# Five row-moving DMAs a tile, the triples' third piece on both halves of TensorE's columns, and nine picked fields

**Profiler page.** The page is one execution under the profiler, slowest core; times in us unless marked ns, Lnnn a source line. Parts: engine busy times, 40 slices in busy tenths (PEclk is TensorE's granted clock), DMA queues, the critical chain, the costliest instruction groups (busy, mean ns, idle before and its releaser), DMA issues.

```text
span 563.8 us, 21872 instructions
## 1 busy us (share of the span) xinstructions
PE 459.0 (81%) x9121; PEld 419.0 (74%) x9121; DVE 340.6 (60%) x1514; ACT 324.4 (58%) x868; POOL 297.6 (53%) x295
## 2 busy tenths in 40 slices
PE   3946526928998989989989999998979997987647
PEld 2636525827987888978888888888969996987646
DVE  7868698550786666666664747684865676640000
ACT  2844536342465667756767575766666774687312
POOL 6877877777777777777777777774000000000000
PEclk9995766957899999989998999999999997999788
DMA  8500000311110211011101111111010000000000
GB/s 332 170 15 15 10 14 13 116 34 20 36 20 18 40 19 39 21 39 20 38 19 38 19 38 21 40 19 34 9 26 7 26 8 9 7 6 8 7 5 1
DMA packets 23875, 19.42 MB, mean 34 GB/s; under 512 B 10721, under 2 KB 22401, under 8 KB 23649
## 3 DMA queue, kind: packets, MB, share of 16 engines
q1 hardware_dynamic: 13824, 11.82, 6.8%
q0 software_dynamic: 9216, 4.74, 4.9%
q10 hardware_dynamic: 736, 1.47, 0.8%
HBM read 16.00 MB, written 0.04 MB: 28 GB/s over the span
## 4 chain that ended last, share of the span: by engine, by line
PE 47%; SPq 19%; ACT 18%; issue 6%; POOL 3%; DMA 3%; DVE 3%; DVEq 0%; ACTq 0%
PE ps_t L904 24%; SPq L377 19%; ACT tt L730 16%; PE ps_z L933 11%; PE ps_s L917 4%; POOL gathered L416 3%; DMA tt<-tt 2%; PE ps L967 2%; PE ps_z L943 1%; PE ps L957 1%; ACT w2t L769 1%; PE ps L958 1%; DVE prod L619 1%; DVE prod L625 1%; PE ps L974 1%
## 5 line engine op out<-in xcount | busy, mean ns | idle before, releaser
L416 POOL DMA_INDIRECT gathered<-in_tbl,idx_all x288 | 296.8, 1031 | 90.3 <-issue 87.5
L730 ACT ACTIVATE tt<-ps_t 32x96 f32<-32x96 f32 (+6 forms) x592 | 228.4, 386 | 145.0 <-PE ps_t L904 125.3
L933 PE MATMUL ps_z<-tt,cw 128*128 128x128 f32 x928 | 128.9, 300 | 33.4 <-DMA tt<-tt 32.6
L933 PEld LDWEIGHTS ps_z<-tt,cw 128*128 128x128 f32 x928 | 121.1, 212 | 39.5 <-DMA tt<-tt 35.2
L567 DVE TENSOR_REDUCE gathered<-ps_s 128x128 f32<-128x384 f32 x32 | 17.8, 557 | 146.1 <-PE ps_s L917 110.5
L904 PE MATMUL ps_t<-w2t,prod 64*64 64x64 f32 x3072 | 80.2, 234 | 25.9 <-ACT tt L730 11.5
L904 PE MATMUL ps_t<-bd,prod 64*64 64x64 f32 x3072 | 81.4, 237 | 24.1 <-ACT tt L730 14.7
L904 PEld LDWEIGHTS ps_t<-bd,prod 64*64 64x64 f32 x3072 | 73.0, 141 | 33.0 <-issue 16.8
L904 PEld LDWEIGHTS ps_t<-w2t,prod 64*64 64x64 f32 x3072 | 71.6, 139 | 34.2 <-ACT tt L730 11.5
L619 DVE TENSOR_TENSOR prod<-et,ps_e 128x16 f32<-128x16 f32 (+3 forms) x832 | 94.4, 190 | 0.0
L625 DVE TENSOR_TENSOR prod<-et,ps_e 128x256 f32<-128x256 f32 (+4 forms) x224 | 80.7, 418 | 1.1
(11 more groups left out here) (114 smaller groups left out, 301.6 us busy)
## 6 DMA issues: line engine op xcount, KB each, us to landing
gathered<-in_tbl,idx_all POOLq DMA_INDIRECT x288
ids_b<-hot_ids SPq DMA_DIRECT2D x14, 256.0 KB
late<-tt SPq DMA_DIRECT2D x208, 4.5 KB
tt<-tt SPq DMA_DIRECT2D x208, 2.0 KB
w2t<-in_w2t SPq DMA_DIRECT2D x2, 832.0 KB, 12.9
tt<-in_hot SPq DMA_DIRECT2D x1, 1280.0 KB, 13.1
late<-tt SPq DMA_DIRECT2D x80, 0.5 KB
late<-in_wt ACTq DMA_DIRECT2D x2, 512.0 KB
```

The lines of the kernel that those rows point to most:

```text
L416: pool.indirect_dma_start(out=gathered[:, b, f * DIM:(f + 1) * DIM], out_offset=None, in_=tables[f], in_offset=bass.IndirectOffsetOnAxis(a ...
L730: return nc.scalar.activation(dst, src, ACT.Copy)
L933: nc.tensor.matmul(z2_ps, cw[:, c, :], tt[p][:, pieces[c][1], :], start=(i == 0), stop=(i == N_PIECES - 1))
```

**Old kernel.**

- Time, median of 3 runs: 567.65 us (561.66 to 576.43)
- Profiled execution's own time: 565.78 us
- Its span: 563.8 us
- Granted TensorE clock, mean: 0.915 of full speed
- TensorE busy (weight loads apart): 459.0 us, 81% of the span
- VectorE, ScalarE, GpSimd busy: 340.6, 324.4, 297.6 us
- The chain that ended last: TensorE 47%, SyncE's queue 19%, ScalarE 18%

**Task.**

```python
e = stack([tbl_f[ids[:, f]] for f in range(26)], axis=1)      # 2048 x 26 x 32
x1 = einsum('bik,bjk,hij->bhk', e, e, W1) + b1                # 128 maps
x2 = einsum('bik,bjk,hij->bhk', x1, e, W2) + b2
z = concatenate([x1, x2], axis=1).sum(axis=-1)                # 2048 x 256
h = maximum(concatenate([z, dense_ctx], axis=1) @ W_top1 + b_top1, 0)
h = maximum(h @ W_top2 + b_top2, 0)
y = h @ W_top3
```

**Modification.** Three things change. First, the moves of one tile are merged into five DMAs: where one DMA moved the rows of one field, one now moves those of all fields, and the rows of two weight tables are put into the matching order on the host. Second, TensorE's triples are issued for two samples at a time; the third piece of the even samples goes to the first half of the array's columns (as it did for all samples), that of the odd samples to the second half, and its PSUM buffer holds half a tile, so that it has its own pair of semaphores. ScalarE copies the first two pieces after each group and the third after each half; in the program of a turn the dense layers and the parts of z2 stand in other places between the groups. Third, field 14 becomes a ninth picked field, with one gather less in each tile; two small buffers for the ids move into memory of prod.

```diff
-HOT = [16, 17, 20, 23, 24, 25, 2, 10]
+HOT = [14, 16, 17, 20, 23, 24, 25, 2, 10]
...
-HOT_CHUNKS_OF = [10, 10, 10, 10, 10, 10, 8, 8]
-ROUNDS = [range(0, 4), range(4, 8)]
+HOT_CHUNKS_OF = [10, 10, 10, 10, 10, 10, 10, 8, 8]
+ROUNDS = [range(0, 5), range(5, 9)]
...
+PARTS_OF = [GROUPS, 2]
...
-ARRAYS = [(0, 0), (0, 1), (1, 0), (2, 0), (2, 1), (1, 1)]
+TURN = [(0, 0), (1, 0), (2, 0), (1, 1), (0, 1), (2, 1)]
...
-MOVES = 2 * HALF + NLONE + 2
+MOVES = 5
...
-                sp.wait_ge(t_copied, GROUPS * (t + 1))
+                for n in range(2):
+                    sp.wait_ge(t_copied[n], PARTS_OF[n] * (t + 1))
                 wait(sp, z_done, t - 1)
-                moved = [(gx[p][b * E_LOW:(b + 1) * E_LOW, :], tt[p][0:E_LOW, S_E + b, :]) for b in range(HALF)]
-                moved += [(tt[p][PIECE + b * E_HIGH:PIECE + (b + 1) * E_HIGH, SLOT_ONE[1], :],
-                           tt[p][E_AT:PIECE, S_0 + 1 + b, :]) for b in range(HALF)]
-                moved += [(gx[p][HALF * E_LOW + j:HALF * E_LOW + j + 1, :],
-                           tt[p][ONE_X:ONE_X + 1, S_E + HALF + j, :]) for j in range(NLONE)]
+                moved = [(gx[p][0:E_LOW * HALF, :], tt[p][0:E_LOW, S_E:S_E + HALF, :]),
+                         (tt[p][PIECE:ONE_B_ROWS, SLOT_ONE[1], :], tt[p][E_AT:PIECE, S_0 + 1:S_0 + 1 + HALF, :]),
+                         (gx[p][E_LOW * HALF:GX_ROWS, :], tt[p][ONE_X:ONE_X + 1, S_E + HALF:S_E + HALF + NLONE, :])]
...
-            def triples_out(t, g):
-                p = t % 2
+            def copy_triples(t, n, row, rows, at, s0, c0, count, samples):
+                return copy(
+                    tt[t % 2][at:at + rows, s0:s0 + count, :].rearrange("p s (q r) -> p s q r", q=QUADS)[:, :, :, samples],
+                    ps_t[n][row:row + rows, :, :].rearrange("p q (r s) -> p s q r", s=COLS)[:, c0:c0 + count, :, :])
+            def first_two_out(t, g):
                 if g == 0:
                     wait(act, z_done, t - 1)
-                act.wait_ge(t_done, GROUPS * t + g + 1)
+                act.wait_ge(t_done[0], PARTS_OF[0] * t + g + 1)
                 samples = slice(g * GR, (g + 1) * GR)
                 own = U0 - OWN_FIRST
+                for row, rows, at, s0, c0, count in [
+                        (0, P, 0, S_0, C_ONE, HALF + 1), (PIECE, PIECE, PIECE, S_1, 0, HALF),
+                        (0, BLOCK, 2 * BLOCK, S_OWN, own, OWN_SLOTS),
+                        (0, BLOCK, 3 * BLOCK, S_OWN, own + OWN_SLOTS, OWN_SLOTS),
+                        (BLOCK, BLOCK, BLOCK, S_E, C_LONE, NLONE)]:
+                    last = copy_triples(t, 0, row, rows, at, s0, c0, count, samples)
+                last.then_inc(t_copied[0], 1)
+            def third_out(t, h):
+                act.wait_ge(t_done[1], PARTS_OF[1] * t + h + 1)
+                own = C_B + U0 - OWN_FIRST
                 kept = KEPT_AT[1] // BLOCK * BLOCK
-                parts = [(0, 0, P, 0, S_0, C_ONE, HALF + 1), (0, PIECE, PIECE, PIECE, S_1, 0, HALF),
-                         (1, 0, PIECE, 0, S_1, 0, HALF + 1),
-                         (0, 0, BLOCK, 2 * BLOCK, S_OWN, own, OWN_SLOTS),
-                         (0, 0, BLOCK, 3 * BLOCK, S_OWN, own + OWN_SLOTS, OWN_SLOTS),
-                         (1, kept, BLOCK, 0, S_OWN, C_B + own, OWN_SLOTS),
-                         (1, kept, BLOCK, BLOCK, S_OWN, C_B + own + OWN_SLOTS, OWN_SLOTS),
-                         (1, 0, BLOCK, 0, S_E, C_B, HALF + NLONE), (0, BLOCK, BLOCK, BLOCK, S_E, C_LONE, NLONE)]
-                for n, row, rows, at, s0, c0, count in parts:
-                    last = copy(
-                        tt[p][at:at + rows, s0:s0 + count, :].rearrange("p s (q r) -> p s q r", q=QUADS)[:, :, :, samples],
-                        ps_t[n][row:row + rows, :, :].rearrange("p q (r s) -> p s q r", s=COLS)[
-                            :, c0:c0 + count, :, :])
-                last.then_inc(t_copied, 1)
+                for odd in range(2):
+                    samples, first = slice(h * HR + odd, (h + 1) * HR, 2), odd * PIECE
+                    for row, rows, at, s0, c0, count in [
+                            (0, PIECE, 0, S_1, 0, HALF + 1),
+                            (kept, BLOCK, 0, S_OWN, own, OWN_SLOTS),
+                            (kept, BLOCK, BLOCK, S_OWN, own + OWN_SLOTS, OWN_SLOTS),
+                            (0, BLOCK, 0, S_E, C_B, HALF + NLONE)]:
+                        last = copy_triples(t, 1, first + row, rows, at, s0, c0, count, samples)
+                last.then_inc(t_copied[1], 1)
+            def half_out(t, h):
+                for g in range(h * GPH, (h + 1) * GPH):
+                    first_two_out(t, g)
+                third_out(t, h)
...
                 z_out(s - 2)
-                triples_out(s, 0)
+                first_two_out(s, 0)
+                first_two_out(s, 1)
+                third_out(s, 0)
                 h1_out(s - 2)
-                triples_out(s, 1)
-                h2_out(s - 2)
-                triples_out(s, 2)
+                first_two_out(s, 2)
                 if s < LAST:
                     for i in range(SIDE):
                         diagonal(s + 1, i)
-                triples_out(s, 3)
+                h2_out(s - 2)
+                first_two_out(s, 3)
+                third_out(s, 1)
                 y_out(s - 2)
...
-                wait(pe, t_copied, GROUPS * t + g)
-                for j in range(GR):
-                    r = g * GR + j
-                    for piece, u in ARRAYS:
-                        rows, first = slice(u * ARRAY, (u + 1) * ARRAY), piece % 2 * PIECE
-                        last = nc.tensor.matmul(
-                            ps_t[piece // 2][first:first + PIECE, u * SIDE:(u + 1) * SIDE, j * COLS:(j + 1) * COLS],
-                            prod[h][rows, r - h * HR, PIECE_AT[piece]:PIECE_AT[piece] + PIECE],
-                            bd[p][rows, r, :, :], start=True, stop=True)
-                last.then_inc(t_done, 1)
+                wait(pe, t_copied[0], PARTS_OF[0] * t + g)
+                if g % GPH == 0:
+                    wait(pe, t_copied[1], PARTS_OF[1] * t + h)
+                for j in range(0, GR, 2):
+                    for piece, odd in TURN:
+                        r = g * GR + j + odd
+                        n = piece // 2
+                        first = (odd if n == 1 else piece) * PIECE
+                        c0 = ((r - h * HR) // 2 if n == 1 else j + odd) * COLS
+                        for u in range(QUADS // SIDE):
+                            rows = slice(u * ARRAY, (u + 1) * ARRAY)
+                            last = nc.tensor.matmul(
+                                ps_t[n][first:first + PIECE, u * SIDE:(u + 1) * SIDE, c0:c0 + COLS],
+                                prod[h][rows, r - h * HR, PIECE_AT[piece]:PIECE_AT[piece] + PIECE],
+                                bd[p][rows, r, :, :], start=True, stop=True)
+                        if j == GR - 2 and (piece, odd) == (0, 1):
+                            last.then_inc(t_done[0], 1)
+                if g % GPH == GPH - 1:
+                    last.then_inc(t_done[1], 1)
...
-                top1(s - 2)
                 triples(s, 1)
                 if s == 2:
                     pick_rows(3, 1)
+                top1(s - 2)
+                z2_part(s - 1, 0, 13)
+                triples(s, 2)
                 top2(s - 2)
-                z2_part(s - 1, 0, MOVED_FROM // 2)
-                triples(s, 2)
-                z2_part(s - 1, MOVED_FROM // 2, MOVED_FROM)
                 if s + 2 < TILES:
                     pick_rows(s + 2, 0)
                 triples(s, 3)
                 top3(s - 2)
-                z2_part(s - 1, MOVED_FROM, N_PIECES)
+                z2_part(s - 1, 13, N_PIECES)
...
-    z_rows[1, PIECE:ONE_B_ROWS] = w1x[:, 0:E_HIGH].reshape(-1)
-    z_rows[2, 0:HALF * E_LOW] = w1x[:, E_HIGH:].reshape(-1)
+    z_rows[1, PIECE:ONE_B_ROWS] = w1x[:, 0:E_HIGH].T.reshape(-1)
+    z_rows[2, 0:HALF * E_LOW] = w1x[:, E_HIGH:].T.reshape(-1)
...
```

More of the change, by code:

```diff
@@ L209, in build @@
         row_no = sb("row_no", [HOT_P, HOT_CHUNKS])
-        ids_i = sb("ids_i", [TILES, HOTS * P], i32)
-        ids_h = sb("ids_h", [TILES, HOTS * P], f16)
         ids_b = [sb(f"ids_b{p}", [P, 2, IDS_ROW + 2], f16) for p in range(2)]
@@ L214, in build @@
         uv_mem = sb("uv_mem", [P, 2 * (HALF - U0) * max(TERMS[2:])])
+        ids_mem = prod[0][0:TILES, :, :].rearrange("p r c -> p (r c)")
+        ids_i = ids_mem[:, 0:HOTS * P].bitcast(i32)
+        ids_h = ids_mem[:, HOTS * P:HOTS * P + HOTS * P // 2].bitcast(f16)
         cb_all = late[:, 0:2 * HALF * P].rearrange("p (n d c) -> p n d c", n=2, d=HALF)
@@ L308, in build @@
         prod_ready = [sem(f"prod_ready{h}") for h in range(2)]
-        t_done, t_copied = sem("t_done"), sem("t_copied")
+        t_done = [sem(f"t_done{n}") for n in range(2)]
+        t_copied = [sem(f"t_copied{n}") for n in range(2)]
         gx_ready = [sem(f"gx_ready{p}") for p in range(2)]
```

(18 more changed lines are left out.)

**Effect.** New time over old: 0.8641, so faster.

| | before | after |
|---|---|---|
| Time, median | 566.95 us (561.66 to 576.43) | 488.54 us (487.52 to 488.81) |
| Ratio | | 0.8641, 95% interval 0.8579 to 0.8702 |
| Span of the profiled execution | 563.8 us | 486.6 us |
| Granted TensorE clock, mean | 0.915 | 0.958 |
| Chain that ended last | TensorE 47%, SyncE's queue 19%, ScalarE 18% | TensorE 44%, ScalarE 34%, SyncE's queue 1% |

What follows compares the result with a forecast made beforehand. TensorE's own work and SyncE's 33 serial small DMAs a tile bound it. 13 turns save 40 us, the tail 13, the first z2 some 10, preparation costs about 2: roughly 61 of 567 us, giving 506 us, 487 to 526.

Steps and rivals of the forecast that it cites:

- z2's wait for the last landing: z2 waits for SyncE's 33 small DMAs; waits summing to 32.6 us go once five DMAs are issued.
- the low clock after it: TensorE's clock after z2's waits: by estimate 8 us of low clock go with them.
- 2.5 us a turn: Steady loop: about 2.5 us of waits and clock saved from a turn of 28.2 us.
- 13 us in the tail: After the last DMA lands, the 24.9 us wait shrinks to some 11 us of other products, saving 13 us.
- 10 in the head: The first z2, held by the moves in the same way, gives some 10 us.
- the fuller half of the columns sets the pace: TensorE's triples: evenly spread products cut a group from 2.08 to about 1.56 us, 2.1 us a tile.
- 1 us was allowed: New waiting from ScalarE's copies in another order: about 1 us a tile.
- which the forecast took as unchanged: ScalarE copies the same number of elements in as many instructions, only in another order.
- rightly called a cost: Ninth picked field: ten more products on TensorE, 0.5 us a tile, and about 2 us of preparation.
- 40 were forecast: Steady loop: a turn falls from 28.2 to 25.1 us, so 13 turns save 40 us.
- an oversized one for the rest: Per turn beside the moves: less 2.1 us for triples, plus 1.0 of new waits and 0.5 for picks.
- strongest way to the other side: Third piece's half-long buffer hold: TensorE waits for ScalarE twice a tile, 2 us more each; 575 us; slower 0.02.

**Why the forecast had the right side, and where its sizes were off.**

The kernel went from 566.95 to 488.54 us, 78.4 us less; the forecast was 506 us, some 61 us less, with 487 to 526 as its range. The side and the place were right. The main cause is the number of DMAs that SyncE issues: with the merge of 33 moves into five alone, the kernel before fell from 565.66 to 492.09 us (ratio 0.8802, interval 0.877 to 0.8834), 73.6 us where the whole change gave 78.4; by the fastest runs 67.5 where it gave 74.1. The forecast gave this part 55 us, and the other two parts together some 6.

The moves, step by step (the head ends and the tail begins with the first triples of tile 2 and of tile 15; 13 turns of one tile each lie between). The forecast took their price to be z2's wait for the last landing and the low clock after it: 2.5 us a turn, 13 us in the tail and 10 in the head. With the moves alone the 13 turns fell by 40.6 us (3.1 a turn), the tail by 16.9 and the head by 16.3. The step that failed is the one that counted only waits and the clock after them. The 2.5 us a turn match the 32.6 us of waits in the whole span and the 8 us of clock, shared among 16 tiles. But only 10.6 of the 32.6 us lie in the 13 turns, 0.8 a turn; the other 22 lie in the head and the tail, and the forecast counted those there once more. That 2.5 came near 3.1 is luck. With the moves alone TensorE's busy time in the 13 turns fell by 20.9 us with the same instructions (granted clock 0.97 before, 0.99 then). What was left out is what the small DMAs do to the rest while they are issued. Put behind the five moves, 28 small DMAs of constant rows that no computing engine waits for took the kernel from 492.09 to 538.17 us (528.00 the fastest run); the same 171 rows in three DMAs left it at 492.35. So the count of DMAs, with whatever each brings along, is the price, not the rows, their bytes or z2's wait for them. Why TensorE's products become slower by it stays open.

The triples. The forecast that the fuller half of the columns sets the pace was right: a group fell from 2.08 to 1.63 us (1.56 forecast), and with the odd samples' third piece put back on the first half, all else unchanged, a group took 2.08 us again and the kernel 502.47 us. The Trainium skill's page "TensorEngine Tiling (Array Packing)", section "Key Properties", says that tiles of the array load and multiply in parallel; these 64x64 groups agree, with 2.08 and 1.63 us for the same 96 records.

What became of that gain. TensorE saves 4 times 0.45 us a turn, 23 us in 13 turns. But the 13 turns take 331.6 us with the moves alone and 331.6 us in the whole change. The stretch of the 13 turns of the kernel after (length, then TensorE's busy time):

```profile
112.97:444.54 331.57, 301.85 (x7462) 284.02 (x7463) 253.56 (x1158) 249.03 (x611) 199.60 (x202) 0.99 0.16 28
```

TensorE is busy 17.9 us less than with the moves alone (319.73), the ninth field's picks included. Its waits for ScalarE's copies in this stretch rose from 7.4 us to

```profile
PE ps_t L935 <- ACT tt L736: 24.1, 33, 1.3
```

1.3 us more a turn, where 1 us was allowed. With the ninth field taken out of the new kernel, TensorE is busy 22.2 us less than with the moves alone (297.54) and waits 23.3 us for ScalarE's copies, and the 13 turns take 326.9 us: of some 23 us saved, 4.7 come out. Part of the waiting may come from ScalarE itself, which the forecast took as unchanged: it is busy 249.0 instead of 243.0 us in the loop. The copies of the third piece now write every second sample, and take longer; no run changed that alone. By shape (line, shape and count, then busy us, mean ns and idle time) they were before

```profile
L730 ACT ACTIVATE tt<-ps_t 32x576 f32<-32x576 f32 x29 | 18.6, 640 | 0.3
L730 ACT ACTIVATE tt<-ps_t 64x448 f32<-64x448 f32 x30 | 16.1, 537 | 0.4
```

and are after

```profile
L736 ACT ACTIVATE tt<-ps_t 32x576 f32<-32x576 f32 x32 | 22.5, 702 | 0.4
L736 ACT ACTIVATE tt<-ps_t 64x448 f32<-64x448 f32 x32 | 19.0, 592 | 0.6
```

The ninth picked field was rightly called a cost: with eight fields the kernel takes 480.94 us, 7.6 us less, against some 8.5 forecast (0.5 us a turn and 2 of preparation). Without it, the triples' part, with the new order of the program, is worth 11.2 us over the moves alone (492.09 to 480.94).

The sum. The 13 turns fell by 40.6 us and 40 were forecast, because an undersized term for the moves (2.5 us a turn against 3.1) and an oversized one for the rest (0.6 against nothing) cancelled. So the miss lies in the head (130.8 to 113.0 us) and the tail (60.8 to 42.1), which gave 36.5 us where 21 were forecast; 33.2 of it came with the moves alone. There the forecast had z2's waits nearly right (22 us measured, 23 forecast) and counted nothing for TensorE's slower work: its busy time fell by 4.9 us in the head's last turn (granted clock 0.70 before, 0.82 then) and by 4.6 in the tail (0.89, then 1.00).

The forecast's strongest way to the other side, TensorE held up by ScalarE twice a tile until the gain is eaten, did come about in large part for the triples inside the loop, though the products did overlap better; the moves' gain stands apart from it. And the other two parts pay only once the moves are merged: with the 33 small moves put back into the new kernel it took 579.96 us (567.85 to 582.07), no better than the 565.66 us (558.78 to 574.00) of the kernel before. Why it gains nothing there stays open.

**What to carry to other kernels.**

A queue that issues many small DMAs a turn cost more here than the wait at its end: count the issues, and merge rows into one DMA wherever an order of the rows allows it, before tuning the engines. To measure it, put idle DMAs of the same number into a kernel that does not need them. An engine made faster beside another that shares its buffers can hand most of its gain on as waits; look first at what its consumer does in the same turn.

**What the runs showed of the hardware that was not expected.**

Small DMAs slowed engines that did not wait for them, and in these traces only while GpSimd's indirect gathers ran. With 28 idle DMAs a turn, turns took 28 to 36 us while gathers ran (some of them at a lower clock) and 23.8 to 24.5 us after; without them, 25.9 and 23.8 us. (The end of the gathers was seen in the trace, not varied by a run.) The delay shows in the timeline of that kernel (start, duration, instructions, idle time before them). In a turn with gathers, at full clock, a group of triples breaks into pieces and takes 3.74 us:

```profile
255.91 19.46 SPq L385 DMA_DIRECT2D spare<-cw  x28
...
265.83 1.93 PE L914 MATMUL ps_t<-bd,prod 64*64 64x64 f32 x67 [0.49 <-ACT tt L740]
267.97 1.06 PE L914 MATMUL ps_t<-bd,prod 64*64 64x64 f32 x24 [0.21 <-issue]
269.21 0.36 PE L914 MATMUL ps_t<-bd,prod 64*64 64x64 f32 x5 [0.17 <-issue]
```

After the gathers the group is whole, although the idle DMAs are issued as before:

```profile
452.02 19.45 SPq L385 DMA_DIRECT2D spare<-cw  x28
...
453.87 2.08 PE L914 MATMUL ps_t<-w2t,prod 64*64 64x64 f32 x96
```

Of the 64 groups, 31 are whole and take 2.08 us with the 28 idle DMAs, 32 in the kernel before, but 48 with the five moves alone and 48 with the idle rows in three DMAs.

VectorE's reduction, too, begins up to 1.3 us after TensorE's picks end in turns with gathers, and 0.03 to 0.04 us after them once the gathers are over. But this happens in kernels with few DMAs as well (1.32 us in the kernel after, from 222.51 to 223.83; 1.22 us with the idle rows in three DMAs), so it is not what the small DMAs cost.

Which part of the chip they share is not shown here, nor whether it is the gathers' transfers or GpSimd's own work that matters. The Trainium skill's page "DMA: Bandwidth & Descriptors", section "Issuing engines are not separate DMA queues", says that DMAs issued by ScalarE, SyncE and GpSimd all run on the same 16 DMA engines and interleave. That fits small DMAs and gathers meeting there, but these runs do not show why TensorE's own products become late. One candidate that no run tested is the supply of instructions: the profile lists queues of instruction packets (q8, 71 packets of 1.16 MB in all, with the 28 idle DMAs) beside the data queues.
